# Two routing lists and five early expert tiles in a vision block with mixture of experts

### What does this kernel compute?

```python
x = x + (o @ proj_w.T + proj_b)
xn2 = _layernorm(x, norm2_w, norm2_b).reshape(-1, C)
T = xn2.shape[0]
logits = xn2 @ w_gate
top_vals, top_idx = jax.lax.top_k(logits, TOPK)          # TOPK = 2
gates = jax.nn.softmax(top_vals, axis=-1)
gates_full = jnp.zeros((T, E), xn2.dtype).at[jnp.arange(T)[:, None], top_idx].add(gates)

def body(acc, p):
    w1, bb1, w2, bb2, g = p
    h = jax.nn.gelu(xn2 @ w1 + bb1, approximate=False)   # 192 -> 768
    return (acc + g[:, None] * (h @ w2 + bb2), None)     # 768 -> 192
moe_out, _ = jax.lax.scan(body, jnp.zeros_like(xn2), (W1, b1, W2, b2, gates_full.T))
return x + moe_out.reshape(Bx, Nx, C)
```

### What was edited?

The pairs are listed twice. A first routing round over token tiles 0 to 5 (`FIRST`) takes at most `EARLY` = 5 expert tiles, all of them full, in expert order; a second round over all nine token tiles leaves out the pairs that the first took, and lists the rest. Routing, gathers, expert products and scatters become steps of ORDER, so that the five early tiles stand among the last attention steps and those of the second round; the layer norm batch of tiles 7 and 8 is cut so that tiles 0 to 5 are a prefix. The base rows of the output and the gates are stored in two parts. The rings of gathered rows and of results grow from 3 to 5 (`XR`) and from 2 to 4 (`YR`). All fillers but those of `kvr` go, and so does the making of eight of the 18 0/1 tables on ACT (now all on VectorE). The number of expert tiles in all stays as it was, since only full ones are taken early. Cut to its core:

```diff
-PAIRED = FULL - 2
+EARLY = 5
+FIRST = 6
+PAIRED = FULL - 3
+MT2 = MT - EARLY
+BEYOND = 4096.0
+XR = 5
+YR = 4
...
-SPLIT = (0, 2, 4, 6, TILES)
-BATCH = {"a": (0, 3, 5, 7, TILES), "2": SPLIT, "b": SPLIT, "g": SPLIT}
+SPLIT = (0, 2, 4, 7, TILES)
+BATCH = {"a": (0, 3, 5, 7, TILES), "2": SPLIT, "b": SPLIT, "g": (0, 2, 4, FIRST, TILES)}
...
+exp:10 exp:11 ot:0 pv:2 ot:1 pv:3 sc:0:2 vl:1:1 s:12 s:13 pt:4 pt:5 s:14 s:15 exp:12 exp:13 rv:7 ot:2 pv:4 sc:1:2
+s:16 s:17 pt:6 ot:3 pv:5 vm:1:1 vl:0:2 pt:7 exp:14 exp:15 exp:16 exp:17 ot:4 ot:5 pv:6 pv:7 vm:0:2 rv:8 proj:0
+base:0 ff:3 pt:8 stats:g:0 stats:b:3 pt:9 ot:6 ot:7 vl:1:2 vm:1:2 pv:8 pv:9 proj:1 apply:g:0 apply:b:3 pt:10 pt:11 stats:g:1
+ot:8 ot:9 pv:10 pv:11 turn:g:0 turn:b:3 apply:g:1 ot:10 ot:11 qk:3 logits:0 proj:2 base:1 spread:0:3 spread:1:3 vt:3
+stats:g:2 turn:g:1 sc:0:3 s:18 vl:0:3 vl:1:3 apply:g:2 s:19 exp:18 exp:19 turn:g:2 logits:1 logits:2 s:20 exp:20 mask:0
+s:21 exp:21 rank:0 sc:1:3 slots:0 s:22 exp:22 vm:0:3 s:23 exp:23 vm:1:3 tables:0 gtab base:2 ship:0 pt:12 pt:13 list:0
+listed:0 b1 we:0 we:1 ga:0 ga:1 ga:2 ga:3 ga:4 pv:12 pt:14 pv:13 ot:12 pt:15 pv:14 ot:13 pv:15 ot:14 ot:15 proj:3
+xt:0 stats:g:3 tg:0 h:0 gelu:0 xt:1 apply:g:3 we:2 tg:1 h:1 turn:g:3 gelu:1 base:3 ship:1 xt:2 tg:2 y:0 we:3 gd:0 sa:0 logits:3 mask:1
+tg:3 h:2 gelu:2 xt:3 rank:1 slots:1 y:1 gd:1 sa:1 tables:1 h:3 gelu:3 y:2 xt:4 tg:4 we:4 list:1 gd:2 sa:2 h:4 gelu:4 listed:1
+ga:5 ga:6 we:5 y:3 gd:3 sa:3 ga:7 xt:5 tg:5 y:4 gd:4 sa:4 h:5 ga:8 we:6 gelu:5 xt:6 tg:6 xt:7 ga:9 we:7
...
-FILL = "kvr:0:0=4 kvr:0:1=3 logits:2=3 turn:g:3=5 logits:3=3 rank=6 list=14 xt:0=11 xt:1=3"
+FILL = "kvr:0:0=4 kvr:0:1=3"
...
 def moe_jobs():
-    out = [("b1",), ("rank",), ("list",)]
-    out += [("xt", 0), ("xt", 1), ("h", 0, 0), ("h", 0, 1), ("xt", 2)]
-    for j in range(0, PAIRED, 2):
+    out = []
+    for j in range(EARLY, PAIRED, 2):
         out += [("h", j + 1, 0), ("h", j + 1, 1), ("h", j + 2, 0), ("h", j + 2, 1)]
         out += [("xt", j + 3), ("xt", j + 4), ("y", j), ("y", j + 1)]
...
-        XG = [vs_[:, XW * i:XW * (i + 1)] for i in range(3)]
-        YG = [fcarve(C) for _ in range(2)]
+        YG = [fcarve(C) for _ in range(YR)]
...
-            sp.wait_ge(gates_ready, 1)
-            sp.dma_start(xh_dram[:, 256:XW].rearrange("(t p) e -> p t e", p=T), GF).then_inc(gates_stored, 16)
-            sp.wait_ge(h_done, TILES)
-            sp.dma_start(out[0:TOK, :].rearrange("(t p) c -> p t c", p=T), H[:, :, :]).then_inc(base_stored, 16)
-            sp.wait_ge(index_ready, 1)
-            sp.dma_start(out[TOK:TOK + 128, :], O[:, 0, :]).then_inc(base_stored, 16)
-            sp.wait_ge(base_stored, 32)
+                if kind == "mask":
+                    sp.wait_ge(gates_ready, g + 1)
+                    lo, hi = parts[g]
+                    sp.dma_start(xh_dram[T * lo:T * hi, 256:XW].rearrange("(t p) e -> p t e", p=T), GF[:, lo:hi, :]).then_inc(gates_stored[g], 16)
+                if kind == "ship":
+                    lo, hi = parts[g]
+                    sp.wait_ge(h_done, hi)
+                    sp.dma_start(out[T * lo:T * hi, :].rearrange("(t p) c -> p t c", p=T), H[:, lo:hi, :]).then_inc(base_stored[g], 16)
+
+            sp.wait_ge(index_ready, 2)
+            sp.dma_start(out[TOK:TOK + 128, :], O[:, 0, :]).then_inc(spare_cleared, 16)
+            sp.wait_ge(spare_cleared, 16)
             n_used = used(sp)
 
             def landed(a):
...
+            def gather(j):
+                if j == 0:
+                    full(pool, ("pt", 3 * (GI // 2) - 1))
+                    pool.wait_ge(list_ready, 1)
+                    pool.wait_ge(gates_stored[0], 16)
+                    for g in range(G - 1):
+                        pool.wait_ge(xh_stored[g], 32)
+                if j == EARLY:
+                    pool.wait_ge(list_ready, 2)
+                    pool.wait_ge(gates_stored[1], 16)
+                    pool.wait_ge(xh_stored[G - 1], 32)
+                if j >= XR:
+                    full(pool, ("xt", j - XR))
+                    pool.wait_ge(gate_taken, j - XR + 1)
+                pool.indirect_dma_start(XG[j % XR], None, xh_dram[0:T * (FIRST if j < EARLY else TILES), :],
+                                        bass.IndirectOffsetOnAxis(ap=IG[:, j:j + 1], axis=0)).then_inc(gathered[j % XR], 16)
+
+            def scatter(j):
+                taken(pool, ("y", j))
+                if j == 0:
+                    pool.wait_ge(index_ready, 1)
+                    pool.wait_ge(base_stored[0], 16)
+                else:
+                    pool.wait_ge(scattered, 16 * j)
+                if j == EARLY:
+                    pool.wait_ge(index_ready, 2)
+                    pool.wait_ge(base_stored[1], 16)
+                    pool.wait_ge(spare_cleared, 16)
+                pool.indirect_dma_start(out[:, :], bass.IndirectOffsetOnAxis(ap=IS[:, j:j + 1], axis=0),
+                                        YG[j % YR], None, compute_op=ALU.add).then_inc(scattered, 16)
+
...
+            def masks(r):
+
+                lo, hi = parts[r]
+                if r == 0:
+                    ch.step(dve.memset(IXF[:, :], -1.0))
+                else:
+                    dve.wait_ge(gates_ready, 1)
+                ch.step(CP(ct(IXF)[:, :, lo:hi], TIX[:, lo:hi, 0:2].rearrange("p t c -> p c t")))
+                ch.step(TTR(MK, bc(iota[:, 0:E].unsqueeze(1).unsqueeze(3), [T, 2, E, TILES]), bc(ct(IXF).unsqueeze(2), [T, 2, E, TILES]), ALU.is_equal))
+                ch.step(TTR(M12, MK[:, 0], MK[:, 1], ALU.add))
+                dve.sem_inc(mask_ready, 1)
+
+                ch.step(dve.tensor_tensor_scan(CUM[:, :], const_("keep", T), M12[:, :], 0.0, ALU.mult, ALU.add))
+                ch.step(TTR(EXC, CUM, M12, ALU.subtract))
+                dve.sem_inc(mask_ready, 1)
+                TTR(DD[:, lo:hi], TOP[:, lo:hi, 1], TOP[:, lo:hi, 0], ALU.subtract).then_inc(top_ready, 1)
+
+            def slots(r):
+
+                ps = full(dve, ("rank", r))
+                rank = et(ps[0:T, 0:TILES * E])
+                if r == 0:
+                    ch.step(TS(TE, ps[0:T, T:T + E], -63.5, WHOLE, ALU.add, ALU.add))
+                else:
+                    ch.step(TTR(TE, ps[0:T, T:T + E], KX, ALU.subtract))
+                    ch.step(TS(TE, TE, 63.5, WHOLE, ALU.add, ALU.add))
+                ch.step(TS(TE, TE, WHOLE, None, ALU.subtract))
+                ch.step(dve.tensor_tensor_scan(END, const_("ones", T)[:, 0:E], TE, 0.0, ALU.mult, ALU.add))
+                ch.step(TTR(BASE, END, TE, ALU.subtract))
+                if r == 0:
+                    ch.step(TS(KX, BASE, -1.0, 128.0 * EARLY, ALU.mult, ALU.add))
+                    ch.step(STT(KX, KX, 0.0, TE, ALU.max, ALU.min))
+                else:
+                    ch.step(TTR(BASE, BASE, KX, ALU.subtract))
+                ch.then(TTR(et(OUTSIDE), rank, bc(KX.unsqueeze(2), [T, E, TILES]), ALU.is_ge if r == 0 else ALU.is_lt))
+                ch.step(TTR(et(SF), rank, bc(BASE.unsqueeze(2), [T, E, TILES]), ALU.add))
+                dve.sem_inc(bank_free[PLACE[("rank", r)][0]], 1)
+                ch.step(STT(SF, OUTSIDE, BEYOND, SF, ALU.mult, ALU.add))
+                ch.step(TTR(TMP, MK, bc(et(SF).unsqueeze(1), [T, 2, E, TILES]), ALU.mult))
+                ch.step(RED(ct(SL), TMP.rearrange("p c e t -> p c t e"), AX.X, ALU.add))
+
+                ch.step(TS(AQ, SL, -31.5, WHOLE64, ALU.add, ALU.add))
+                ch.step(TS(AQ, AQ, WHOLE64, None, ALU.subtract))
+                ch.step(TTR(BB, SL, AQ, ALU.subtract))
+
+            def tables(r):
+
+                n, tiles, half, aa, rt, oneb = ((2 * EARLY, FIRST, HALF1, AA1, RT1, ONEB1), (2 * MT2, TILES, HALF, AA, RT, ONEB))[r]
+                if r:
+                    full(dve, ("pt", G * GI // 2 - 1))
+                for c in range(2):
+                    i = slice(tiles * c, tiles * (c + 1))
+                    ch.then(TTR(aa[:, i, :], bc(half.unsqueeze(1), [T, tiles, n]), bc(ct(AQ)[:, c, 0:tiles].unsqueeze(2), [T, tiles, n]), ALU.is_equal))
+                ch.settle()
+                for c in range(2):
+                    i = slice(tiles * c, tiles * (c + 1))
+                    TTR(rt[:, i, :], aa[:, i, :], bc(const_("token", T)[:, 0:tiles].unsqueeze(2), [T, tiles, n]), ALU.mult).then_inc(rt_ready, 1)
+                    TTR(oneb[:, i, :], bc(iota[:, 0:64].unsqueeze(1), [T, tiles, 64]), bc(ct(BB)[:, c, 0:tiles].unsqueeze(2), [T, tiles, 64]),
+                        ALU.is_equal).then_inc(table_ready, 1)
+                first, m = ((0, EARLY), (EARLY, MT2))[r]
+                ch.step(TTR(EJC[:, 0:m, :], bc(slot[:, 0:m].unsqueeze(2), [T, m, E]), bc(END.unsqueeze(1), [T, m, E]), ALU.is_ge))
+                ch.step(RED(EJ[:, first:first + m], EJC[:, 0:m, :], AX.X, ALU.add))
+                ch.step(TS(EJI[0:T, first:first + m], EJ[:, first:first + m], float(E - 1), None, ALU.min))
+                if r:
```

(164 more changed lines are left out.)

324 lines of the change are left out of this document (99 added, 225 removed).

### What does the profiler show before the change?

The page is one execution under the profiler, slowest core; times in us unless marked ns, Lnnn a source line. Parts: engine busy times, 40 slices in busy tenths (PEclk is TensorE's granted clock), DMA queues, the critical chain, the costliest instruction groups (busy, mean ns, idle before and its releaser), DMA issues.

```text
span 338.8 us, 7332 instructions
## 1 busy us (share of the span) xinstructions
PE 304.0 (90%) x2495; PEld 257.4 (76%) x2495; DVE 198.4 (59%) x529; ACT 187.2 (55%) x491; POOL 82.6 (24%) x88
## 2 busy tenths in 40 slices
PE   8997996689698999999988999999999999999940
PEld 5985784467467696859766788798999999999930
DVE  0734998797997663145666888876244444444240
ACT  1044444924669647668778997224655555555420
POOL 9710002000000102010100001113345666666332
PEclk9999999959979999999999999999999999999995
DMA  7990000000000069169713343223123333333222
GB/s 218 359 319 10 0 3 0 1 0 2 0 0 0 0 216 333 38 175 291 231 45 82 86 116 126 80 61 103 46 41 56 57 56 57 51 53 52 28 28 23
DMA packets 24112, 29.18 MB, mean 86 GB/s; under 512 B 6138, under 2 KB 19818, under 8 KB 24074
## 3 DMA queue, kind: packets, MB, share of 16 engines
q1 hardware_dynamic: 20186, 23.87, 23.5%
q0 software_dynamic: 3888, 4.81, 9.1%
HBM read 23.56 MB, written 5.11 MB: 85 GB/s over the span
## 4 chain that ended last, share of the span: by engine, by line
PE 52%; DVE 14%; DMA 10%; ACT 9%; issue 7%; SPq 3%; POOL 2%; POOLq 1%; DVEq 0%; ACTq 0%
PE banks L1666 7%; DMA out<-ffn 6%; PE banks L1637 6%; PE banks L1505 5%; PE banks L1389 5%; PE banks L1395 4%; PE banks L1390 4%; PE banks L1646 3%; PE banks L1398 2%; ACT patch L901 2%; PE banks L1472 2%; DMA patch<-in_xp 2%; PE banks L1473 2%; PE banks L1549 1%; PE banks L1561 1%
## 5 line engine op out<-in xcount | busy, mean ns | idle before, releaser
L689 POOL TENSOR_TENSOR rs<-va,consts 128x4 f32<-128x4 f32 (+3 forms) x16 | 14.6, 914 | 187.3 <-DVE va L1040 99.3
L972 ACT ACTIVATE ffn<-banks,ffn 128x128 f32<-128x128 f32 x120 | 33.1, 376 | 29.8 <-PE banks L1646 24.4
L721 POOL DMA_INDIRECT out<-ffn x20 | 32.4, 1622 | 37.0 <-DMA out<-ffn 27.5
L1666 PE MATMUL banks<-arena,ffn 128*128 x240 | 41.1, 327 | 0.0
L1666 PEld LDWEIGHTS banks<-arena,ffn 128*128 128x128 f32 x240 | 38.7, 190 | 0.3 <-issue 0.2
L711 POOL DMA_INDIRECT vs<-xh_scratch,ffn x21 | 21.2, 1010 | 18.6 <-issue 8.2
L791 ACT ACTIVATE ht<-banks,chans 128x256 f32<-128x256 f32 (+3 forms) x32 | 16.9, 584 | 10.1 <-PE banks L1445 9.8
L1505 PE MATMUL banks<-rvw,ffn 128*128 128x192 f32 x108 | 19.2, 328 | 1.1 <-ACT ffn L872 1.1
L1338 DVE TENSOR_SCALAR kvrw<-patch,ffn 128x192 f32 x20 | 6.6, 329 | 22.8 <-issue 13.3
L1430 PEld LDWEIGHTS banks<-arena,patch 128*128 128x128 f32 x108 | 17.8, 190 | 1.9 <-issue 1.0
L1430 PE MATMUL banks<-arena,patch 128*128 128x192 f32 x108 | 19.0, 329 | 0.2
(11 more groups left out here) (233 smaller groups left out, 701.3 us busy)
## 6 DMA issues: line engine op xcount, KB each, us to landing
arena<-in_w SPq DMA_DIRECT2D x8, 576.0 KB, 7.6
patch<-in_xp SPq DMA_DIRECT2D x8, 384.0 KB, 6.2
arena<-in_w1a SPq DMA_DIRECT2D x8, 384.0 KB, 7.0
vs<-v_scratch SPq DMA_DIRECT2D x24, 114.8 KB
arena<-in_w1b SPq DMA_DIRECT2D x16, 96.0 KB, 5.8
out<-h SPq DMA_DIRECT2D x1, 864.0 KB
ffn<-in_kfw SPq DMA_DIRECT2D x1, 768.0 KB, 7.8
patch<-in_b SPq DMA_DIRECT2D x1, 768.0 KB, 4.5
```

The lines of the kernel that those rows point to most:

```text
L721: pool.indirect_dma_start(out[:, :], bass.IndirectOffsetOnAxis(ap=IS[:, j:j + 1], axis=0), YG[j % 2], None, compute_op=ALU.add).then_inc(s ...
L972: ins = A(HST[j % 2][:, 128 * m:128 * (m + 1)], ps[:, 128 * (m % 3):128 * (m % 3 + 1)], ACT.Gelu, bias=BIAS[j % 4][:, m:m + 1])
L1666: ins = mm(ps[:, 0:C], HST[j % 2][:, 128 * k:128 * (k + 1)], W2[:, bass.ds(e, 1), C * k:C * (k + 1)], start=(k == 0), stop=(k == HB - 1))
```

### How long did it take before?

| what | us |
|---|---|
| median of 3 runs | 340.55 (338.63 to 340.59) |
| span of the profiled execution | 338.8 |
| PE busy | 304.0 (90%) |
| DVE busy | 198.4 (59%) |
| ACT busy | 187.2 (55%) |
| POOL busy | 82.6 (24%) |

### What did the forecast say?

The prediction took a chain from last gate logits to first expert tile as the bound. Filling its 16.6 us gains 16 us, VectorE gives back 8 us; it wrote net 9 us off, 340.55 - 9 = 331.5 us, range 323 to 342.

### Faster or slower?

Slower: a run takes 11.0% more time than it did.

The changed kernel takes 377.24 us (median of 4 runs, 375.99 to 379.17) where the kernel before took 339.75 us beside it: a ratio of 1.110, 95% interval 1.104 to 1.116. It is slower by 37 us. The profiled execution has a span of 376.2 us (before: 338.8 us), so the two traces stand for the medians.

A forecast was written before the change was run, and what follows sets the result against it.

The forecast's parts named there:

- What bounds the kernel: From last gate logits to first expert tile, 16.6 us: a chain binds, not work; 12.0 us of TensorE's time there is filler.
- What the early tiles give: Five early tiles, 21.9 us of TensorE work, under the second routing: tile 5 starts near 243 us, kernel ends 16 us sooner.
- The tail: At the kernel's end the last scatters follow one another; taken as unchanged, since the last fifteen tiles are made as before.
- The step that failed: VectorE's second-round work and early tiles' copies and gates: half delays the last logits or second list, giving back 8 us.
- Group 3's attention also starts later, with no filler in its gaps: Attention of the last image group: said to start later with no filler in its gaps; no size of its own given.
- The 7 us for the second round's work on VectorE: Second round of masks, slots and tables on VectorE: perhaps 7 us, estimated from 11.82 us less the weight copies.
- The strongest way to the other side: VectorE's in-order queue stalls attention and routing, TensorE's clock falls: 20 us loss against 16 gain, 345 us; slower by over 1%: 0.16.

### Why was the prediction wrong?

The forecast was 331.5 us (323 to 342); measured were 377.2 us.

**The main cause is the new order of the steps ahead of the last gate logits.** The kernel before with that order alone, one list and no early tiles, took 370.1 us, 31 of the 37 us. Its engines do the same work (997 matmul passes before and 1009 with the new order from 140 us to the last gate logits; VectorE busy 52.7 and 54.4 us), but TensorE is idle for 21.1 us there instead of 4.6 us and its passes take 12.8 us more at a lower clock, so that the last gate logits begin at 248.7 us instead of 219.4 us. TensorE takes its steps in the order of the program. In the old order a wait for VectorE or ScalarE had ready matmuls of another image group ahead of it. In the new one the last group's scores stand behind the others' gate logits, and the transposes that need its softmax follow with nothing between, a wait of 5.2 us; transposes of normalised tokens wait 4.6 us for VectorE in three places of the last layer norm, and 3.5 us in two places of the norm ahead of the attention.

Which moved steps cost how much is shown in part. With only the layer norms and gate logits of tiles 2 to 5 pulled ahead of attention steps that are ready, the kernel took 355.6 us, 16 us more than before; there two groups of transposes wait 3.3 and 2.8 us. With the last group's scores late and the layer norms pulled ahead it took 355.5 us, also 16 us more. The other half of the 31 us goes with the mixing block's last steps, which the new order puts later; this is inferred from runs that left them out.

**What bounds the kernel.** The prediction said that a chain binds between the last gate logits and the first expert tile, and that fillers hide it. That reading of the kernel before stands. It overlooked that the stretch before, from 140 to 219 us, was full for another reason: TensorE was idle there for only 4.6 of 79.4 us because of its order, and the change gave up that order.

**What the early tiles give.** The forecast took 16 us for them, the 16.6 us between the gate logits and the first tile if all were filled. No run shows this gain. From the last gate logits to the end the time fell from 119.4 to 110.4 us, but two first products and one second product of early tiles, 8.7 us of TensorE's time, stand ahead of the gate logits in the changed kernel, so the 9.0 us are mostly work that moved. The second product of tile 5, the tile by which the forecast was made, began at 303.2 us instead of 264.5 us. With both rounds and all early tiles behind the last gate logits it began at 282.2 us, still 17.7 us later than before.

**The tail.** It was taken as unchanged, and nearly is: from the second product of tile 5 to the end pass 74.3 us before and 73.0 us after, and in the changed kernel tile 7's first product is already done by then.

**The step that failed.** "and half of this delays the last logits or the second list. That gives back 8 us." The term was sized by VectorE's added busy time, and the delay is not made of busy time. The added work was near what was expected, 7 us over the whole kernel (205.5 and 198.4 us), yet the last gate logits came 46.5 us later: 29.3 us by the order alone, and 17.2 us with the first round and the early tiles standing in that order (their own matmuls included). The sentence "Group 3's attention also starts later, with no filler in its gaps" named the main part and put it at nothing. Its size could have been estimated from the trace of before: from the last group's first scores (186.9 us) to the last gate logits (219.4 us) pass 32.5 us, almost all covered by work of other groups. With the new order alone these scores begin at 219.1 us, behind that other work, and the rest of the chain still takes 29.6 us; in the kernel with late scores and the old mixing block they begin 12.9 us later than before and the last gate logits 12.7 us later.

Two smaller slips are in the sum. The 7 us for the second round's work on VectorE were to be the 11.82 us less the weight copies; those copies are 2.4 us, which leaves 9.5 us. And 16 less 8 is 8 us; the 9 us come only from 16.6 less 8. Neither matters beside the missing term.

**The strongest way to the other side** was near the cause: stalls in VectorE's queue, gaps on TensorE and a lower clock. But it gave 20 us of loss against a gain of 16 us, 4 us in all, where 37.5 us were measured, so its 345 us also fell short; and it blamed attention and routing stalling each other, where most of the loss comes without any routing round.

**The clock** is a part of the loss that follows from the waits. In the new order alone, passes at a lower clock make 12.8 of the 29.3 us. Keeping TensorE busy in the waits gives little of it back: with 61 fillers put back into the waits, the changed kernel's mean granted clock from 140 us to the last gate logits rose from 0.80 to 0.93, and the kernel went from 377.2 to 371.9 us, 5 us. The Trainium skill, page "TensorE: Matmul & The Clock Gate", section "Terms", gives the cost of the gate as the throttled time x (1 - K/N), which by the mean clocks would be an estimate of 0.20 x 125.8 = 25 us without and 0.07 x 121.4 = 8 us with the fillers. The runs show 4.5 us of that 17 us difference at the last gate logits. A likely reason, not measured by itself, is that much of the throttled time lay in waits, where no clock helps. The measurement decides.

**The two lists cost by themselves too.** Moved behind the old order, with the last gate logits at 219.7 us as before, both rounds and the five early tiles took 356.4 us, 17 us over one list. From the last gate logits to the second product of tile 5 VectorE was busy for less than half of the time, and TensorE lost 6.7 us to waits and was busy for 10.7 us more, with more passes (a second list, and tile 7's first product) and a clock of 0.81. In an earlier placing, with the second round's slots behind a weight copy that waits for tile 0, it was 361.9 us, and VectorE stood idle for 9.95 us with those ready slots behind that copy. The Trainium skill, page "TensorE: Matmul & The Clock Gate", opening table, says that VectorE's queue is strictly first in, first out, and that TensorE's reorder window pulls weight loads ahead of matmuls in flight. The traces agree that ready steps stay behind one that waits, in the 9.95 us and in the last group's transposes, which with the layer norms pulled ahead are held back from 202.8 to 213.8 us behind two waits. The changed kernel with the old order restored up to the third projection (`proj:2`), both lists kept, took 361.4 us. So neither part of the change paid in any placing that was run. Whether one exists in which the early tiles fill the routing without a loss elsewhere stays open.

### What carries over to other kernels?

In a kernel whose engines each walk one fixed list of steps, a full TensorE row is a property of the order: before steps are moved, list for each wait what ready work stands ahead of it, and price a moved step by the length of the chain behind it that loses its cover, not by the busy time that is added. Early work only gains if the point it is meant to bring forward, here tile 5, does come sooner. Test the reordering alone first, with all new work left out: here it would have shown 31 of 37 us.

### What did the runs show of the hardware?

Short waits cost twice. In the kernel before with only the layer norms and gate logits of tiles 2 to 5 pulled ahead, after waits of 3.30 and 2.83 us with 0.73 us of work between, eight transposes took 1.93 us instead of 1.04 us, and the granted clock stayed at 0.50 from 210 to 220 us although TensorE was busy for all 10.00 us of that window:

```profile
210.00:220.00 10.00, 10.00 (x66) 8.94 (x65) 3.65 (x21) 2.98 (x7) 0.00 (x0) 0.50 0.19 80
```

The columns are the window, its length, the busy time (and instructions) of TensorE's matmuls, its weight loads, VectorE, ScalarE and GpSimd, the granted clock, the DMA share and GB/s. At the lower level, 0.50, a full busy digit hides half of the engine's speed, so the PE row has to be read with the PEclk row under it.
